# State space: the decay exponents of the last three head pairs repeated by TensorE in PSUM, instead of stored to HBM and loaded broadcast

### What is the reference?

```python
A = -jnp.exp(A_log)
dt = jax.nn.softplus(dt_proj + dt_bias)
dA = jnp.exp(A[None, None] * dt[..., None])          # per token, head, state
dB = B_proj * dt[..., None]
def step(h, inp):
    dA_t, dB_t, C_t, x_t = inp
    h = dA_t[..., None] * h + dB_t[..., None] * x_t[:, :, None, :]
    y_t = jnp.einsum('bns,bnsd->bnd', C_t, h)
    return (h, y_t)
```

### What does the change do?

The segment sums of the first pair of heads still go over HBM. For the other three, each of the 24 tiles now gets them from TensorE in PSUM (`repeat_segments`): the column of dt of one head, broadcast to 64 columns, is the weight, and the matrix of segments (128 x 768) is what streams through; the two heads of the pair go to the lower and the upper 64 partitions. ScalarE takes the exponential from PSUM, tile by tile. One buffer of two PSUM banks (4 and 5) is used for this, so the pair products keep two buffers instead of three. The repeats stand between the pair products of the tiles of the head pair before.

```diff
-                return flat[:, g % 3 * 4 * PC:(g % 3 + 1) * 4 * PC].rearrange("p (x n) -> p x n", x=4)
+                return flat[:, g % 2 * 4 * PC:(g % 2 + 1) * 4 * PC].rearrange("p (x n) -> p x n", x=4)
...
-            exps = [2, 6, 10, 14]
+            fill = ((0, 1, 2), (3, 4, 5), (6, 7), ())
...
-            out_banks, turn_banks, gate_banks = (2, 3, 4, 5), (0, 1, 0, 1), (6, 7, 2, 3)
+            out_banks, turn_banks, gate_banks = (4, 5, 0, 1), (2, 3, 2, 3), (6, 7, 4, 5)
             def exps_for(c, h):
-                return (exps[c - 1] if c else 0) + (h + 1) * (2 if c else 1)
+                return h + 1 if c == 0 else 2 + (c - 1) * NT + NT // 2 * (h + 1)
...
-                    for c in range(2):
-                        for h in range(2):
-                            if c == 0:
-                                sp.wait_ge(s_st[h], 64)
-                            for par in range(2):
-                                sp.dma_start(dec[64 * par:64 * par + 64, c, 4 * h:4 * h + 4, :, :].rearrange("p j l t -> p (j l t)"),
-                                             seg_rows[2 * c + par, 4 * h:4 * h + 4, :].rearrange("j x -> (j x)").partition_broadcast(64)
-                                             ).then_inc(s_ld[c][h], 16)
-                    sp.wait_ge(s_pm, 4 * CI)
-                    for c in range(2, CI):
-                        for q in range(4):
-                            if c == 3:
-                                sp.wait_ge(s_e, exps[1] + q + 1)
-                            for par in range(2):
-                                sp.dma_start(stage[q][64 * par:64 * par + 64].rearrange("p j l t -> p (j l t)"),
-                                             seg_rows[2 * c + par, 2 * q:2 * q + 2, :].rearrange("j x -> (j x)").partition_broadcast(64)
-                                             ).then_inc(s_lq[q], 16)
+                    for h in range(2):
+                        sp.wait_ge(s_st[h], 64)
+                        for par in range(2):
+                            sp.dma_start(dec[64 * par:64 * par + 64, 0, 4 * h:4 * h + 4, :, :].rearrange("p j l t -> p (j l t)"),
+                                         seg_rows[par, 4 * h:4 * h + 4, :].rearrange("j x -> (j x)").partition_broadcast(64)
+                                         ).then_inc(s_ld[h], 16)
...
-                        if k in (0, 2, 4):
+                        if k in (0, 2):
                             pe.wait_ge(s_gz, k // 2 + 1)
                         if k % 2 == 0:
-                            wait(pe, s_gr, k // 2 - 2)
+                            wait(pe, s_gr, k // 2 - 1)
...
+                    def repeat_segments(c, j):
+                        wait(pe, s_e, 2 + (c - 1) * NT + j)
+                        for k0, k1 in ((0, 512), (512, SEG)):
+                            for par in range(2):
+                                n = j * NH + 2 * c + par
+                                mm = pe.matmul(ps[64 * par:64 * par + 64, 4 + k0 // 512, 0:k1 - k0], dt[:, n:n + 1].broadcast_to([P, 64]),
+                                               c_sel[:, k0:k1], start=True, stop=True)
+                        mm.then_inc(s_rp, 1)
...
+                    pe.wait_ge(s_xd, NT)
                     for g in range(GROUPS):
-                        pairs(2 * g)
-                        pairs(2 * g + 1)
+                        c = 2 * g // NT
+                        tiles = fill[g % (NT // 2)] if c < CI - 1 else ()
+                        for x in range(3):
+                            if x < len(tiles):
+                                repeat_segments(c + 1, tiles[x])
+                            if x < 2:
+                                pairs(2 * g + x)
                         if g >= 1:
                             apply(g - 1)
...
+                    def decay(c, j):
+                        act.wait_ge(s_rp, (c - 1) * NT + j + 1)
+                        if c >= 2:
                             act.wait_ge(s_g, (c - 1) * NT // 2)
-                            src = stage[q].rearrange("p j l t -> p (j l t)")
-                        nc.scalar.activation(dst, src, ACT.Exp, scale=aneg[:, c:c + 1]).then_inc(s_e, 1)
+                        nc.scalar.activation(dec[:, c % 2, j, :, :].rearrange("p l t -> p (l t)"), flat[:, 4 * 512:4 * 512 + SEG],
+                                             ACT.Exp, scale=aneg[:, c:c + 1]).then_inc(s_e, 1)
...
                     for g in range(GROUPS):
                         c, x = 2 * g // NT, g % (NT // 2)
+                        if c < CI - 1:
+                            for j in fill[x][0:2]:
+                                decay(c + 1, j)
                         begin(g)
                         if c < CI - 1:
-                            for q in ((0, 1), (2,), (3,), ())[x]:
-                                decay_quarter(c + 1, q)
+                            for j in fill[x][2:]:
+                                decay(c + 1, j)
```

More of the change, by code:

```diff
@@ L1060, in state_space @@
             segs = xn_flat[:, 0:2 * SEG].rearrange("p (g x) -> p g x", g=2)
-            stage = [x.rearrange("p (j l t) -> p j l t", j=2, l=LV) for x in
-                     (win[:].rearrange("p h e -> p (h e)")[:, 0:2 * SEG], win[:].rearrange("p h e -> p (h e)")[:, 2 * SEG:4 * SEG],
-                      xn_flat[:, 0:2 * SEG], xnT[:].rearrange("p h t -> p (h t)")[:, 0:2 * SEG])]
             seg_rows = nc.dram_tensor("seg_rows", (NH, NT, SEG), F32).ap()
@@ L1078, in state_space @@
             s_st = [sem(f"ss_segments_stored{g}") for g in range(2)]
-            s_ld = [[sem(f"ss_segments_loaded{c}_{h}") for h in range(2)] for c in range(2)]
-            s_lq = [sem(f"ss_segments_staged{q}") for q in range(4)]
+            s_ld = [sem(f"ss_segments_loaded{h}") for h in range(2)]
+            s_rp = sem("ss_segments_repeated")
             s_e = sem("ss_decay_ready")
@@ L1173, in pairs @@
                             pe.wait_ge(s_fr, LV * (2 * c + j // 4 + 1))
-                        if k in (0, 2, 4):
+                        if k in (0, 2):
                             pe.wait_ge(s_gz, k // 2 + 1)
                         if k % 2 == 0:
-                            wait(pe, s_gr, k // 2 - 2)
+                            wait(pe, s_gr, k // 2 - 1)
                         def product(par, p0, p1, at, f, g):
-                            bank, col = k // 2 % 3 * 2 + par, k % 2 * PC + at
+                            bank, col = k // 2 % 2 * 2 + par, k % 2 * PC + at
                             dst = ps[p0:p1, bank, col:col + math.prod(g.shape[1:])]
@@ L1287, in evict, with decay_half @@
                             nc.scalar.copy((bT if m < 3 * CI else cT)[:, c, :], src).then_inc(s_ev, 1)
[L1288 to L1298, removed]
+                    def decay_half(h):
+                        act.wait_ge(s_ld[h], 32)
+                        x = dec[:, 0, 4 * h:4 * h + 4, :, :].rearrange("p j l t -> p (j l t)")
+                        nc.scalar.activation(x, x, ACT.Exp, scale=aneg[:, 0:1]).then_inc(s_e, 1)
+                    def decay(c, j):
+                        act.wait_ge(s_rp, (c - 1) * NT + j + 1)
+                        if c >= 2:
                             act.wait_ge(s_g, (c - 1) * NT // 2)
-                            src = stage[q].rearrange("p j l t -> p (j l t)")
-                        nc.scalar.activation(dst, src, ACT.Exp, scale=aneg[:, c:c + 1]).then_inc(s_e, 1)
+                        nc.scalar.activation(dec[:, c % 2, j, :, :].rearrange("p l t -> p (l t)"), flat[:, 4 * 512:4 * 512 + SEG],
+                                             ACT.Exp, scale=aneg[:, c:c + 1]).then_inc(s_e, 1)
                     def begin(g):
@@ L1307, in _ @@
                         evict(i)
-                    decay_half(0, 0)
-                    decay_half(0, 1)
+                    decay_half(0)
+                    decay_half(1)
                     evict(9)
@@ L1433, in _ @@
                     dve.wait_ge(s_ev, 16)
-                    for g in range(3):
+                    for g in range(2):
                         nc.vector.memset(two_pairs(g)[:, :, WHOLE:PC], 0.0).then_inc(s_gz, 1)
```

### Where does the old version spend its time?

The page is one execution under the profiler, slowest core; times in us unless marked ns, Lnnn a source line. Parts: engine busy times, 40 slices in busy tenths (PEclk is TensorE's granted clock), DMA queues, the critical chain, the costliest instruction groups (busy, mean ns, idle before and its releaser), DMA issues. The chain is left out here.

```text
span 1090.3 us, 20084 instructions
## 1 busy us (share of the span) xinstructions
PE 832.4 (76%) x6977; PEld 581.0 (53%) x6977; DVE 455.0 (42%) x1263; ACT 257.3 (24%) x523; POOL 268.5 (25%) x299
## 2 busy tenths in 40 slices
PE   4999996677628998869987697485665666669966
PEld 3456564255414555555456676264554556557845
DVE  3223225566542222233656667796522222221115
ACT  2122222453422121112453302200111111111140
POOL 0200002002312000000125431303655656553310
PEclk9999996878778999997995559888988888865558
DMA  9999942001951699911854301004665656667737
GB/s 340 370 338 411 411 179 65 13 2 33 392 171 51 263 371 407 408 67 30 187 112 103 75 4 39 1 0 121 198 193 190 199 178 196 185 209 210 217 134 274
DMA packets 70616, 200.32 MB, mean 184 GB/s; under 512 B 11889, under 2 KB 37713, under 8 KB 64657
## 3 DMA queue, kind: packets, MB, share of 16 engines
q1 hardware_dynamic: 60562, 176.29, 46.7%
q0 software_dynamic: 7680, 20.98, 6.4%
q10 hardware_dynamic: 2304, 2.10, 0.6%
HBM read 185.51 MB, written 13.83 MB: 183 GB/s over the span
## 5 line engine op out<-in xcount | busy, mean ns | idle before, releaser
L1822 PE MATMUL ps<-moe_xgT,moe_wgu 128*128 128x128 f32 (+1 forms) x640 | 119.8, 342 | 25.5 <-DVE moe_xgT L1882 11.7
L1822 PEld LDWEIGHTS ps<-moe_xgT,moe_wgu 128*128 128x128 f32 x640 | 110.0, 255 | 33.2 <-issue 19.9
L1917 POOL DMA_INDIRECT moe_xg<-xn_rows,moe_idx x80 | 80.0, 1000 | 152.4 <-DVE moe_idx L1877 67.5
L1831 PE MATMUL ps<-moe_wdn,moe_hT 128*128 128x256 f32 (+1 forms) x160 | 67.6, 516 | 52.7 <-DVE moe_hT L1887 46.4
L1887 DVE TENSOR_TENSOR moe_hT<-moe_hs,ps 128x128 f32<-128x128 f32 x80 | 22.8, 285 | 174.9 <-ACT moe_hs L1901 157.2
L1926 POOL DMA_INDIRECT y_rows<-moe_ysb,moe_row x80 | 79.3, 991 | 43.9 <-issue 24.5
L1901 ACT ACTIVATE moe_hs<-ps 128x128 f32<-128x128 f32 x80 | 22.4, 280 | 263.4 <-PE ps L1822 159.8
L1336 POOL TENSOR_TENSOR ss_dec<-ss_dec,ss_cT 128x256 f32<-128x256 f32 x48 | 39.8, 863 | 101.0 <-ACT ss_dec L1291 52.9
L1831 PEld LDWEIGHTS ps<-moe_wdn,moe_hT 128*128 128x128 f32 (+1 forms) x160 | 28.9, 229 | 58.8 <-DVE moe_hT L1887 37.6
L1181 PE MATMUL ps<-ss_dec 64*64 64x32 f32 (+2 forms) x1792 | 46.9, 256 | 15.2 <-issue 13.5
L1149 PE MATMUL ps<-xnT,w_win 128*128 128x512 f32 x128 | 57.6, 608 | 0.0
(11 more groups left out here) (356 smaller groups left out, 1498.9 us busy)
## 6 DMA issues: line engine op xcount, KB each, us to landing
x0ctxT<-ctx_T SPq DMA_DIRECT2D x8, 3202.0 KB, 20.2
x1ctxT<-ctx_T SPq DMA_DIRECT2D x8, 3202.0 KB, 18.1
x0ctxN<-ctx SPq DMA_DIRECT2D x8, 3072.0 KB
x1ctxN<-ctx SPq DMA_DIRECT2D x8, 3072.0 KB
moe_wgu<-moe_gate_up SPq DMA_DIRECT2D x80, 256.0 KB
moe_wdn<-L_ffn_We_down SPq DMA_DIRECT2D x80, 128.0 KB
moe_yg<-y_rows SPq DMA_DIRECT2D x8, 1024.0 KB, 7.5
ss_dec<-seg_rows SPq DMA_DIRECT2D x8, 768.0 KB, 16.7
```

The lines of the kernel that those rows point to most:

```text
L1822: mm = pe.matmul(ps[:, 2 + a2, x * P + c * n_:x * P + (c + 1) * n_], src[:, a4, h, x, :], xgT[:, a2, h, c * n_:(c + 1) * n_], start=h == 0 ...
L1831: mm = pe.matmul(ps[c * n_:(c + 1) * n_, 4 + a2, 0:D], hT[:, a2, c * n_:(c + 1) * n_], src[:, a4, :], start=True, stop=True)
L1917: nc.gpsimd.indirect_dma_start(out=xg[:, a4, :], out_offset=None, in_=xn_rows, in_offset=bass.IndirectOffsetOnAxis(ap=idx[:, a4:a4 + 1], a ...
```

### How fast was the old version?

| what | value |
|---|---|
| time, median of 3 runs | 1090.2 us (1088.0 to 1092.35) |
| the profiled execution: its time / its span | 1092.09 us / 1090.3 us |
| mean granted TensorE clock | 0.818 of full speed |
| first pair product / last `apply` but one ends | 566.5 us / 646.5 us |
| granted clock 566 to 568 us / 569 to 571 us | 1.00 / 0.50 |
| DMA share 566 to 577 us / 612 to 646 us | 1.02 / 0.02 |
| ScalarE, exponentials of 1536 elements a partition | 1.58 us |
| VectorE, the gather of one group | 2.2 us |

### What was predicted before the run?

The prediction took TensorE to bound the pair products, 566.5 to 646.5 us. Its sum, +33 - 14 - 15 - 3 + 5 = +6 us, less about 2 us in the last head pair, gave +4 us: 1094 us, range 1082 to 1112.

### Faster or slower?

Run time went up by 0.74%.

The changed kernel takes 1098.9 us (median of 13 runs, 1096.21 to 1102.43); the kernel before takes 1090.67 us (13 runs beside them). The ratio is 1.0074, 95% interval 1.0055 to 1.0094: slower by 0.7%, about 8 us.

The account below looks back on a forecast made before the run.

Parts of the forecast that it names:

- 24 repeats: On TensorE among the pair products: 24 repeats of segment sums add 33 us at full clock, 67 us at half.
- faster pair products and applies at the higher clock: First three head pairs: 24 tiles, each 0.61 us faster, give back 15 us, the applies about 3 us.
- gaps without a wait for an engine: TensorE's gaps in the pair products, 16.9 us in all: removing the loads takes 14 us away, all on the path.
- waits for the exponential, one buffer: With single-buffered repeats TensorE waits for ScalarE's exponential, about 1.5 us per head pair, 5 us in all.
- waits for VectorE: In the pair products: the sum held no term for them; VectorE keeping up was named in the 1082 us case.
- last head pair: End of the pair products: about 2 us less there, because it starts fast.
- The forecast that the repeats would bring the clock to nearly full: First three head pairs: repeats use all rows and columns, so TensorE's clock, 0.50 before, comes near full.
- The reading that loads held up TensorE's instructions: Pair products: TensorE's gaps, 16.9 us, read as mostly instruction fetches held up behind repeated loads that saturate the DMA.
- The estimate of 1.4 us: One repeat on TensorE, two passes over 768 columns with two groups side by side: 1.4 us at full clock.
- two of pair products instead of three: Buffers of pair products: one fewer costs nothing, since the apply already waits for that gather.
- The strongest case for the other side: Pair products: clock stays full, exponentials hide and VectorE keeps up, about 1082 us; chance of faster 0.2.

### Why was the prediction right: the repeats cost TensorE more than its clock and its gaps gave back?

The forecast was 1094 us, a little slower, with 0.42 on slower and 0.38 on the same time; the kernel takes 1098.9 us, 0.7% more. The main cause was named: TensorE sets the pace of the pair products, and the 24 repeats of segment sums put more work on it than the rest of the change takes away. Added alone to the kernel before, the repeats made the stage 17.8 us longer (79.98 to 97.78 us) and the kernel 1.7% slower (ratio 1.0174, 1.0123 to 1.0224). The whole change, which also takes the transfers away, is 0.7% slower. Term by term, in the stage from the first pair product to the last apply but one (one trace of each kernel):

| term | forecast, us | measured, us | from |
|---|---|---|---|
| 24 repeats | +33 | +36 | 23 at 1.44 us, one at 2.76 us |
| faster pair products and applies at the higher clock | -18 | -16.5 | busy 61.4 us before; 80.8 - 35.9 = 44.9 us after |
| gaps without a wait for an engine | -14 | -13.7 | 16.9 us before, 3.2 us after |
| waits for the exponential, one buffer | +5 | +4.1 | six waits, 0.61 or 1.0 us; 1.3 us more are hidden in the tiles, see below |
| waits for VectorE | 0 | +2.3 | 1.5 us before, 2.9 + 0.9 us after |
| last head pair | -2 | +0.6 | 17.48 us before, 18.06 us after; a part of the terms above |
| stage | +4 | +12.4 | 79.98 us before, 92.36 us after |

- **The clock.** The forecast that the repeats would bring the clock to nearly full held. The granted clock is 0.94 to 1.00 in the three head pairs with repeats and was 0.50 to 0.55 there before. It was 0.53 in the last head pair, which has the same pair products and no repeats. The dense matmuls between the small ones are what differs: the repeats added alone, with the transfers kept, lifted the clock of the same three to 0.88 to 0.94. A tile takes 1.59 us at half, and 1.07 us between two repeats where 0.98 us was forecast. The 0.09 us are again a wait for the exponential: with the repeats made and never read, a tile between two repeats took 0.98 us. In 15 such tiles this is 1.3 us, so single buffering cost about 5.4 us, close to the forecast of 5.
- **The gaps.** The reading that loads held up TensorE's instructions was tested by dose. With the changed kernel's gaps at 3.2 us, the old transfers of the last two head pairs, put back, brought 6.2 us in the profiled execution and raised the median from 1098.9 to 1110.42 us. The same transfers three times over brought 30.3 us of gaps and 1138.24 us. The gaps fall in the middle of a tile's matmuls; once those transfers had ended, by 653 us, and the gap then under way was over, no gap without a wait was longer than 0.99 us. That it is the fetch of instructions that is late is shown by the DMA records of the traces. In that stage of the changed kernel the only DMA traffic left is on two queues of the kind "instruction":

```profile
q8 instruction: 19, 0.31, 1.4%
q14 instruction: 3, 0.02, 0.1%
```

  These are 0.31 MB in 19 packets (the columns are packets, MB and share of 16 engines), about 16 KB each. The Trainium skill says, in "Advanced Engine Details and Errata", section "ISA Cache", that the instruction cache is filled in lines of 16 KB, each 256 instructions; the packets of this trace agree in size. The gaps agree in their distance: with the transfers three times over, nine gaps fell while they ran, each 127 or 128 matmul instructions after the one before, and each of these has a weight load. Each gap ended 1.3 to 1.8 us after a packet of q8 had landed. These packets took 1.24 to 1.36 us, hardly more than the 0.92 to 1.33 us in the changed kernel, but they started 5.5 to 6.7 us after the end of the gap before; in the changed kernel that is 1.1 to 1.2 us. So the fetch starts late and is hardly slower on its way; what holds it until then no run here shows. Where no instructions are fetched, the traffic makes no such gap: in the kernel before, from 536.3 to 552.6 us, the DMA share was 0.98, TensorE ran 42 matmul instructions, most of them over 512 columns, no packet of q8 came, and there was none.
- **The price of a repeat.** The estimate of 1.4 us came from the segment sums, where four column groups ran side by side; two do so as well. The Trainium skill describes this in "TensorE: Matmul & The Clock Gate", section "Part 3: Packing small matmuls — row/col tiling": matmuls at different tile positions run concurrently in the array. The trace agrees. A repeat's four instructions of 512 columns and four of 256 would take 2.7 us in a row, at the 0.45 us that a 512-column instruction of the projections has (eight in 3.60 us); made a second time, a repeat cost 1.29 us.
- **What was mis-sized.** The stage grew by 12.4 us, not 4. The repeats were 3 us dearer, the clock gave 1.5 us less, and two steps were wrong in kind. The last head pair was to be 2 us faster because it starts at the full clock. It was 0.6 us longer: the clock was 0.73 in its first 2 us and 0.50 from then on, so TensorE was busy only 0.7 us less (14.65 instead of 15.32 us), and it was idle 1.25 us more, 1.27 us of it in a wait for VectorE. And VectorE was taken to keep up. As TensorE runs through the tiles without repeats at the end of a head pair and the start of the last one, it comes to the applies before the gathers are done, 2.9 us in four waits. The buffers were sized rightly: two of pair products instead of three cost nothing, no pair product waited for one.

The profiled execution of the changed kernel is 9.6 us longer than that of the kernel before, less than the stage. The loop over the experts, from its first token transpose to the end, took 336.1 us in it and 340.2 us before. In four further kernels with the same code there it took 335.2 to 344.3 us, with no pattern that goes with the change. The 4 us are therefore not put down to it. That the time missed the forecast by 5 us while the stage missed by 8 us may thus be luck in part.

The strongest case for the other side, 1082 us with a full clock and hidden exponentials, did have its clock. It failed at the sum: even without the 5.4 + 2.3 us of waits the stage would be about 5 us longer than before.

### What carries over to other kernels?

Work moved from the DMA to the engine that sets the pace must be paid by what the transfers cost that engine. Here the transfers cost TensorE 13.7 us of gaps and dense repeats gave 16.5 us of clock, against 36 us of repeats and 6 us of new waits. Look at both credits before such a change: "issue" gaps in the middle of matmuls under a full DMA share (here 127 or 128 matmul instructions apart), and small matmuls at the half clock in spite of a busy engine. If the gaps are the larger part, first ask whether the same transfers can run at another time, beside long matmuls, which use up instructions slowly: 42 in 16.3 us here, beside the transfers of the first two head pairs, and no gap. No run here moved the others there.

### What did the runs show of the hardware that was not expected?

TensorE's instructions come by DMA as the data do, and a stream of short matmuls can outrun them. While the transfers ran three times over, 128 matmul instructions took 8.1 to 9.5 us from gap to gap. Without any transfer the changed kernel once ran as many in 2.6 us and then stood 1.19 us, so the last 3.2 us of gaps need no transfer at all.

The gaps grew faster than the traffic. The transfers once, with pauses between them (DMA share 0.28 over the stage), added 3.0 us of gaps to the traced execution; three times over (0.66) they added 27.1 us. In the latter the stage grew by 36 us, as TensorE was also busy 9.2 us longer at a lower granted clock, 0.76 under the transfers. With transfers in the stage the executions also differed more: 1103.71 to 1113.03 us over four runs with the transfers put back, 1096.21 to 1102.43 us over 13 runs without them.
